# Earlier loads and sums of two conditioning matrices in the preparation of a gated recurrence

**Trace summary.** The page is one execution under the profiler, slowest core; times in us unless marked ns, Lnnn a source line. Parts: engine busy times, 40 slices in busy tenths (PEclk is TensorE's granted clock), DMA queues, the critical chain, the costliest instruction groups (busy, mean ns, idle before and its releaser), DMA issues.

```text
span 128.9 us, 7318 instructions; the slowest of 8 cores (127.9 to 128.9 us)
## 1 busy us (share of the span) xinstructions
PE 123.0 (95%) x2980; PEld 109.4 (85%) x2980; DVE 115.2 (89%) x800; ACT 92.7 (72%) x487; POOL 3.1 (2%) x10
## 2 busy tenths in 40 slices
PE   7979999999999999999999999999999999999991
PEld 2357999999999999999999899999999888888880
DVE  0348979999999999999999999999999999999993
ACT  3017668897767888887777888967767777778761
POOL 8100000000000000000000000000000000000000
PEclk9999999999999999999999999999999999999999
DMA  4899500000000020000000010000000020000001
GB/s 125 169 295 296 179 6 3 8 5 0 5 5 3 5 83 8 3 8 5 0 5 5 25 64 5 3 5 5 3 5 5 0 86 5 5 5 5 37 29 25
DMA packets 2769, 4.95 MB, mean 38 GB/s; under 512 B 560, under 2 KB 688, under 8 KB 2736
## 3 DMA queue, kind: packets, MB, share of 16 engines
q1 hardware_dynamic: 2736, 4.49, 11.8%
HBM read 3.43 MB, written 1.06 MB: 35 GB/s over the span
## 4 chain that ended last, share of the span: by engine, by line
PE 62%; DVE 27%; DMA 5%; ACT 2%; issue 1%; SPq 1%; ACTq 0%
PE pre L430 18%; PE pre L383 17%; PE pre L355 11%; PE pre L369 5%; DVE frames L778 5%; DMA u_raw<-u 5%; DVE row L784 5%; PE hh_ps L408 3%; DVE rh_row L784 3%; PE pre L396 3%; PE r_ps L408 3%; DVE h_wide L778 3%; DVE frames L796 2%; DVE terms L778 2%; DVE minus_s L800 1%
## 5 line engine op out<-in xcount | busy, mean ns | idle before, releaser
L383 PE MATMUL pre<-frames,u_lo 128*128 128x48 f16 x693 | 43.6, 183 | 0.0
L383 PE MATMUL pre<-frames,u_hi 128*128 128x16 f16 (+1 forms) x631 | 41.1, 181 | 0.0
L383 PEld LDWEIGHTS pre<-frames,u_lo 128*128 128x128 f16 x693 | 31.0, 96 | 2.1
L383 PEld LDWEIGHTS pre<-frames,u_hi 128*128 128x128 f16 x631 | 29.3, 96 | 0.4
L351 PEld LDWEIGHTS <-u_hi 128*128 128x128 f16 x250 | 23.9, 96 | 0.7
L355 PE MATMUL pre<-frames,u_hi 128*128 128x48 f16 x125 | 23.1, 185 | 0.0
L577 ACT ACTIVATE hh_guess<-pre 128x32 f32<-128x32 f32 x62 | 12.3, 198 | 9.2 <-PE pre L383 7.0
L784 DVE TENSOR_TENSOR_SCAN rh_row<-h_wide,rh_terms 128x64 f16<-128x64 f32 x63 | 18.4, 292 | 0.2
L784 DVE TENSOR_TENSOR_SCAN row<-factors,terms 128x64 f16<-128x64 f32 x62 | 18.1, 292 | 0.3
L661 ACT ACTIVATE factors<-z 128x32 f32<-128x32 f32 x62 | 14.5, 235 | 2.0
L441 PE MATMUL pre<-const-float32-0.0 128*128 128x512 f16 x42 | 14.8, 448 | 0.8 <-PEq L913 0.8
(11 more groups left out here) (81 smaller groups left out, 298.6 us busy)
## 6 DMA issues: line engine op xcount, KB each, us to landing
x_sb<-x_t SPq DMA_DIRECT2D x4, 256.0 KB, 8.7
u_raw<-u SPq DMA_DIRECT2D x3, 256.0 KB, 3.0
w_raw<-w SPq DMA_DIRECT2D x3, 256.0 KB, 9.1
out<-y_sb SPq DMA_DIRECT2D x3, 256.0 KB, 2.8
c_raw<-c SPq DMA_DIRECT2D x2, 256.0 KB, 7.9
c_z_row<-c_z SPq DMA_DIRECT2D x1, 275.0 KB, 6.5
out<-y_sb SPq DMA_DIRECT2D x1, 192.0 KB, 1.9
out<-y_sb SPq DMA_DIRECT2D x1, 48.0 KB, 1.5
```

Source lines behind the costliest of these rows:

```text
L383: mm = nc.tensor.matmul(out_wide, weights[:, g, k, m * P:(m + 1) * P], framed[name][:, k, part], start=False, stop=False, skip_group_check ...
```

**Timings so far.**

- time, median of 3 runs: 130.66 us (130.49 to 131.15)
- profiled execution: time, span of its slowest core: 130.66 us, 128.9 us
- TensorE (PE) matmul busy: 123.0 us, 95%
- VectorE busy: 115.2 us, 89%
- ScalarE busy: 92.7 us, 72%
- granted TensorE clock, slowest core: 0.999
- x's first chunk issued: 2.6 us
- c of hh issued: 3.0 us
- w of z issued: 3.5 us
- c of r issued: 4.0 us
- TensorE's only idle time between 9 and 18 us: 0.26 us ahead of z's products, until w_hi is written
- r's products of chunk 0 end: 17.74 us

**Computes.**

```python
vz = video @ C_z + b_z
vr = video @ C_r + b_r
vh = video @ C + b
xz = einsum('btd,de->bte', seq, W_z)      # likewise xr, xh
def step(h, (xzt, xrt, xht)):
    z = sigmoid(xzt + h @ U_z + vz)
    r = sigmoid(xrt + h @ U_r + vr)
    hh = tanh(xht + r * h @ U + vh)
    return (1 - z) * h + z * hh
out = x + (h of every step)
```

**Change tried.** The transfers of c of hh and c of r are issued ahead of x's first chunk. TensorE sums c of r behind c of hh and ahead of z's products. VectorE makes v of hh and v of r right behind v of z, ahead of x_lo. ScalarE writes the seeds of hh and of r one after the other, ahead of w_hi of hh.

```diff
@@ sync
             sp.dma_start(c_z_row[:], c_z[:, 0:NC * E + NC * B + 3 * NC]).then_inc(c_loaded[Z], 16)
+            sp.dma_start(c_of[H], rows(c_all[1])).then_inc(c_loaded[H], 16)
+            sp.dma_start(c_of[R], rows(c_all[0])).then_inc(c_loaded[R], 16)
             sp.dma_start(chunk_of(x_sb, 0), steps_of(x[0])).then_inc(x_loaded[0], 16)
-            sp.dma_start(c_of[H], rows(c_all[1])).then_inc(c_loaded[H], 16)
             sp.dma_start(w_raw[:, Z], rows(w_all[Z])).then_inc(w_loaded[Z], 16)
-            sp.dma_start(c_of[R], rows(c_all[0])).then_inc(c_loaded[R], 16)
@@ tensor
-            project(0, FIRST_PRODUCTS[Z]).then_inc(z_summed, 1)
             pe.wait_ge(v_ready, 1)
             times_c(R, copies=1)
+            project(0, FIRST_PRODUCTS[Z]).then_inc(z_summed, 1)
             project(0, FIRST_PRODUCTS[H]).then_inc(hh_summed, 1)
@@ scalar
             high_of_u(H)
-            act.wait_ge(v_ready, 2)
-            seed(0, H)
+            for g, ready in ((H, 2), (R, 3)):
+                act.wait_ge(v_ready, ready)
+                seed(0, g)
             high_of_w(H)
@@
             take_z(0)
-            act.wait_ge(v_ready, 3)
-            seed(0, R)
             act.wait_ge(banks_marked, 2)
@@ vector
             make_v(Z)
+            dve.wait_ge(v_summed, 1)
+            make_v(H)
+            dve.wait_ge(v_summed, 2)
+            make_v(R)
             dve.wait_ge(x_hi_ready, part_count(0))
             low_of_x(0, CHUNK)
@@
             low_of_w(Z)
-            dve.wait_ge(v_summed, 1)
-            make_v(H)
             for g in (Z, H):
                 low_of_u(g)
             low_of_w(H)
-            dve.wait_ge(v_summed, 2)
-            make_v(R)
             dve.wait_ge(w_loaded[R], 16)
```

**Predicted.** VectorE sets when z's products start, TensorE bounds the rest, and the recurrence only shifts. Hh's products start 1.2 us later and VectorE's backlog adds 0.3: 1.5 us later, 132.2 us, range 131.5 to 132.9; slower 0.90.

**After the run.** The kernel now needs 1.4% more time.

| kernel | time, us | ratio to before | median span of cores at clock 0.991 or more | cores at clock 0.988 or less |
|---|---|---|---|---|
| before | 130.71 (130.62 beside the first four experiments, 130.73 beside the last two) | 1 | 128.3 | 3 of 104 |
| the change | 132.72 | 1.0138 (1.0100 to 1.0175) | 129.5 | 27 of 48 |

The account below looks back on a forecast made before the run.

Parts of the forecast that it names:

- VectorE sets the start: Preparation: VectorE's x_lo sets when z's products start; v of r ahead of it moves them from 12.19 to about 14.15 us.
- The transfers decide little: Loads in the preparation: w of z, in c of r's old slot, lands by 12.7 us, ahead of its use near 13.8.
- start of z's products: TensorE in the preparation: z's products start at about 14.15 us against 12.19, after standing still some 1.4 us.
- the way to 130.4 us: Preparation, strongest opposing case: z's products follow c of r at 12.73 us, end at 14.42; hh's start 0.26 us sooner.
- c of r out from between: TensorE in the preparation: the sums of c of r, 0.80 us, leave the place between the products of z and hh.
- backlog of VectorE: VectorE after w_hi: remaining w_lo and u_lo run to near 17.1 us, TensorE wants the last near 16.95; 0.3 us more.

Follow-up runs that it names:

- the first four experiments: The change with five zero products (131.79 us), v behind x_lo (132.17), or x's first chunk sent first (134.03); the kernel before with the change's transfers alone (131.75 and 132.70).
- the last two: The change with v behind x_lo and three products of zeros, 131.65 us; the same with the seed of r back behind z, 131.39 us.

**Why the prediction was right in size, and where it was not.**

**Main cause.** The change is 2.0 us slower, and it is two losses of about the same size. Z's products start later, because TensorE stands still for 1.3 us between the sums of c of r and them; this costs 1.2 us (131.79 us with the gap filled by five products of zeros, against 130.62 before). And behind the gap the granted clock of TensorE falls to 0.50 for about 3.5 us on more than half of the cores, which costs another 0.9 us (132.72 with the gap left empty, against 131.79): the same 36 products took 4.87 us on a core that kept its clock and 6.09 us on one that did not.

**VectorE sets the start: right, but not alone.** The prediction said that v of r, now ahead of x_lo on VectorE, holds z's products until 1.4 us behind the sums of c of r, at 14.15 us instead of 12.19. On the slowest core it was 14.02, and on every core of the profiled execution z's products began 1.26 us behind the start of v of r. With the change and x's first chunk sent first again, so that its high part was ready 2 us early, that distance stayed 1.26 us: the order on VectorE is enough.

**The transfers decide little: wrong.** The prediction looked at w of z alone and found it in time. X's first chunk had moved back by two places too; it landed at 12.03 us on the slowest core, held x_hi there, and through ScalarE the products of hh by 0.23 us. It also read the start of z's products as VectorE's from the slowest core of the kernel before, where on six of the eight cores the transfer of w of z set it. With the transfers of the change alone, and all engines in their old order, cores that kept their clock were 0.5 us (profiled execution) to 1.0 us longer than before. The two delays lie side by side and do not add up: the whole change makes such cores 1.2 us longer. So the way to 130.4 us that the prediction named as the strongest on the other side, z's products right behind c of r, did not exist: with v of hh and of r made behind x_lo again the kernel took 132.17 us, and with three products of zeros in the gap, which held the clock, 131.65. The step that takes over there is ScalarE's, on which w_hi of hh stands behind both seeds; with the seed of r back in its old place too it was 131.39 us. How much of the 0.6 us that are then left over the kernel before is the transfers stays open.

The Trainium skill, in "DMA: Bandwidth & Descriptors", section "Queues, rings and completion order", says that each DMA engine takes the descriptors of a ring in order. The trace is in line with it: all loads are issued on one queue, x's first chunk was issued 0.9 us later (2.6 to 3.5 us), and x_hi, which waits for it, started 1.3 us later in the median of the eight cores (9.80 us before, where on some cores x had landed a little sooner still, and 11.06 after).

**The sum: 1.5 us forecast, 1.2 without the clock.** On core 0, less the 0.17 us that it was late already: start of z's products + 1.74 (forecast 1.96), c of r out from between - 0.80 (as forecast), backlog of VectorE + 0.22 for all 36 products (forecast 0.3, though its own two times, 17.1 and 16.95 us, lie 0.15 apart); together 1.16.

**The clock: missed.** The prediction said that TensorE would stand still for some 1.4 us and put no price on it. It did, for 1.3 us, and 27 of 48 spans of a core show a mean clock of 0.988 or less, where 3 of 104 do in the kernel before. Filling the gap with products of zeros, with z's products starting no sooner, brought that to 0 of 72. This is the reason that the time came out at 132.72 and not near 131.8; a sum too large by 0.3 us and a missing 0.9 us left it inside the range, which is luck and no merit of the sum. The Trainium skill, in "TensorE: Matmul & The Clock Gate", section "HAM oscillation — how this bites in real kernels", tells of a kernel whose waits for transfers throttle TensorE again, so that the work behind starts cold. The fall from 1.00 to 0.50 behind a wait agrees with it here. But that kernel's waits are drawn as 3 to 5 us, where 1.3 us was enough on five of the eight cores profiled here, and the work behind the gap began at 1.00 and lost the clock 0.4 to 1.5 us later; the measurement decides.

**What to carry to other kernels.**

When a piece of work is moved ahead on one engine, follow its result through the in-order queues of the others: here 0.80 us left TensorE's path, and the wait for it on VectorE held x_lo, and everything behind, by more. A place further back in a shared transfer queue is a cost of the same kind, and should be followed for every transfer that moves, not only for the last one. A gap of about a microsecond on TensorE can have a second price, paid in clock after it; where the slowest of eight cores sets the time, one core that falls is enough (here it was paid in all six runs), and work that is thrown away in the gap bought it back. Look at more than the slowest core before a wait is called the one that decides: here several waits end within a microsecond, and another comes last from core to core.

**What the runs showed of the hardware.**

- A gap on TensorE of 1.3 us amid otherwise dense work was enough for the granted clock to go to 0.50, and it was a matter of the single core: cores 0 and 5 had the same gap at the same place (z's products from 13.60 and 13.61 us), and only core 5 fell, from 15 us on, after it had been busy again for more than a microsecond. With gaps of 0.9 and 1.0 us (v of hh and r made behind x_lo again) two of eight cores of the profile fell as well.
- The length of the gap alone did not decide it: with the transfers alone, seven cores of the profile stood still for 0.7 to 1.7 us ahead of z's products and kept 1.00, and the eighth, with 1.8 us, fell. What else decides stays open.
- The fall can come inside the gap, and last twice as long: with the change and x's first chunk sent first again, one core was at 0.50 from about 13.3 to 20 us, ahead of z's products at 13.90; its 36 products took 7.28 us, and its mean clock was 0.974. With the transfers alone one stretch was as long (14 to 21 us). The others in the profiles of the change and of the two kernels named here lasted about 3.5 us.
- The same 256 KB transfer, x's first chunk from the same place in the same queue, took from 6.9 to 8.5 us to land on the cores of one execution; which wait ends last therefore differs from core to core.
